# Queries' lowest part on VectorE, placement matmuls released part by part, all placed rows copied by ScalarE, and a first batch of six heads instead of eight

**Trace summary.** The page is one execution under the profiler, slowest core; times in us unless marked ns, Lnnn a source line. Parts: engine busy times, 40 slices in busy tenths (PEclk is TensorE's granted clock), DMA queues, the critical chain, the costliest instruction groups (busy, mean ns, idle before and its releaser), DMA issues.

```text
span 110.2 us, 3016 instructions; the slowest of 8 cores (107.2 to 110.2 us)
## 1 busy us (share of the span) xinstructions
PE 96.6 (88%) x1114; PEld 58.5 (53%) x1114; DVE 74.8 (68%) x228; ACT 58.4 (53%) x114; POOL 54.4 (49%) x158
## 2 busy tenths in 40 slices
PE   4998996989499897999996999987999989799960
PEld 4997463245136552364644545545444734499750
DVE  5884498998396989997897698896831120373651
ACT  4013472340293796656786466784656996302530
POOL 6679089952203423935755155585493453305020
PEclk9999999999966999999999999999999999999999
DMA  2975424554533320000000000000000000000002
GB/s 62 191 228 145 70 59 139 180 167 137 118 118 115 91 70 6 0 8 0 1 7 0 2 3 6 2 0 7 1 0 6 2 0 0 6 0 0 6 0 95
DMA packets 4545, 5.64 MB, mean 51 GB/s; under 512 B 1100, under 2 KB 2876, under 8 KB 4532
## 3 DMA queue, kind: packets, MB, share of 16 engines
q1 hardware_dynamic: 4028, 4.68, 16.1%
q10 hardware_dynamic: 504, 0.79, 2.2%
HBM read 2.07 MB, written 0.26 MB: 21 GB/s over the span
## 4 chain that ended last, share of the span: by engine, by line
PE 63%; ACT 8%; SPq 8%; issue 7%; DMA 6%; DVE 5%; POOL 1%; ACTq 0%; POOLq 0%; DVEq 0%
PE acc L1108 16%; PE scores L1140 13%; PE scores L1005 9%; SPq L403 8%; PE shared L942 7%; DMA ka<-k_parts 6%; PE scores L942 4%; PE shared L1117 4%; ACT probs L670 3%; DVE masked_scores L810 2%; PE acc L1055 2%; DVE part_max L778 1%; ACT oT L661 1%; PE scores L957 1%; PE scores L1204 1%
## 5 line engine op out<-in xcount | busy, mean ns | idle before, releaser
L670 ACT ACTIVATE probs<-scores 128x512 f32<-128x512 f32 x72 | 39.5, 598 | 18.4 <-PE scores L1140 18.2
L549 POOL TENSOR_SCALAR_AFFINE_SELECT probs<-probs 128x128 f32<-128x128 f32 (+1 forms) x72 | 20.0, 284 | 29.2 <-ACT probs L670 29.0
L1005 PE MATMUL scores<-ka,qa 128*64 128x512 bf16 (+3 forms) x192 | 27.6, 337 | 4.1 <-DMA ka<-k_parts 1.6
L1140 PE MATMUL scores<-qa,ka 128*64 128x512 bf16 (+7 forms) x256 | 27.6, 295 | 0.0
L1108 PE MATMUL acc<-probs,va 128*32 128x512 f32 (+7 forms) x256 | 19.4, 413 | 0.4 <-ACT probs L670 0.4
L1140 PEld LDWEIGHTS scores<-qa,ka 128*64 128x64 bf16 x256 | 12.3, 110 | 9.5 <-ACT probs L670 5.8
L1005 PEld LDWEIGHTS scores<-ka,qa 128*64 128x64 bf16 x192 | 10.1, 112 | 12.3 <-issue 4.1
L803 DVE TENSOR_REDUCE first_max<-scores 128x1 f32<-128x512 f32 x24 | 15.1, 683 | 1.3 <-PE scores L1005 1.1
L778 DVE TENSOR_REDUCE part_max<-scores 128x1 f32<-128x512 f32 (+1 forms) x18 | 11.5, 685 | 4.1 <-PE scores L1005 1.9
L810 DVE CUSTOM_DVE_ANT_0 masked_scores<-scores,later_keys 128x512 bf16<-128x512 f32 (+3 forms) x24 | 11.7, 487 | 2.6 <-PE scores L1005 2.6
L810 DVE CUSTOM_DVE_ANT_0 masked_scores<-scores,later_keys,first_max 128x512 bf16<-128x512 f32 (+3 forms) x24 | 13.1, 548 | 0.2
(11 more groups left out here) (155 smaller groups left out, 127.0 us busy)
## 6 DMA issues: line engine op xcount, KB each, us to landing
ka<-k_parts SPq DMA_DIRECT2D x9, 96.0 KB
ka<-k_parts ACTq DMA_DIRECT2D x5, 128.0 KB
qa<-q_parts SPq DMA_DIRECT2D x9, 64.0 KB
x<-x_keys SPq DMA_DIRECT2D x2, 256.0 KB, 3.6
ka<-k_parts SPq DMA_DIRECT2D x4, 128.0 KB
qa<-q_parts SPq DMA_DIRECT2D x9, 48.0 KB
wr<-w_rest SPq DMA_DIRECT2D x1, 256.0 KB
x<-x_own SPq DMA_DIRECT2D x1, 256.0 KB, 5.3
```

The costliest lines, as they stand in the source:

```text
L549: g.affine_select(out=cols, in_=cols, compare_op=ALU.is_ge, fill=0.0, base=OWN, pattern=[[0, len(places)], [1, P]], channel_multiplier=-1) ...
L670: s.activation(probs[:, n % PSLOTS, :], banks_of_second[BANK_OF[n]][:, :], ACT.Exp, scale=SCALE).then_inc(exp_done, 1)
L1005: last = mm(bank[P * e:P * e + P, at:at + n], qa[:, 2 * p + e, P * j:P * j + P], ka[:, 2 * p + e, k0:k0 + n], start=at == 0 or not ends, s ...
L1140: last = mm(banks_of_second[BANK_OF[n]][P * e:P * e + P, at:at + count], ka[:, h, k0:k0 + P], qa[:, h, q0:q0 + count], start=True, stop=True)
```

**Starting point.**

| | before |
| --- | --- |
| time, median of 3 runs | 111.13 us (110.07 to 113.34) |
| time of the profiled execution | 111.93 us |
| span of its slowest core (core 4) | 110.2 us |
| spans of all cores | 107.2 to 110.2 us |
| TensorE matmul busy | 96.6 us (88%) |
| VectorE busy | 74.8 us (68%) |
| ScalarE busy | 58.4 us (53%) |
| GpSimd busy | 54.4 us (49%) |
| shares of the chain that ended last | PE 63%, ACT 8%, SP's DMA issues 8%, issue 7%, DMA 6%, DVE 5% |

**Computes.**

```python
# x: (4, 1024, 128); 16 heads of 8 features
def attention(x, W_qkv, W_out):              # called on _layernorm(x)
    qkv = jnp.einsum('bsd,ndh->bnsh', x, W_qkv)
    q, k, v = jnp.split(qkv, 3, axis=-1)
    attn = jnp.einsum('bnqh,bnkh->bnqk', q, k) * head_dim ** -0.5
    attn = jax.nn.softmax(attn + causal_mask, axis=-1)
    out = jnp.einsum('bnqk,bnkh->bnqh', attn, v).reshape(B, -1, S)
    return jnp.einsum('bds,nhd->bsd', out, W_out)

x = x + attention(_layernorm(x), W_qkv, W_out)
x = x + ffn(_layernorm(x))                   # r * (square(relu(xk @ W_k)) @ W_v), r = sigmoid(xr @ W_r)
```

**Patch.** VectorE subtracts the lowest part of the queries beside that of the second half of the keys; GpSimd keeps only that of the first half of the keys. A placement's three matmuls each wait for their own part, where the first of them waited for the lowest. ScalarE copies all six placed blocks (VectorE copied two), and issues six part copies of the first batch (five before), two behind block 3, one behind block 4 and three behind block 5. The first batch holds heads 2 to 7 and the second heads 8 to 15 (2 to 9 and 10 to 15 before), and GpSimd clears their rows in the same portions. In `FILL` chunks 9, 10 and 11 move ahead of `before 1` and the values; ScalarE copies the second half of the values behind the two exponentials of the extra query, and VectorE reads that query's scores behind chunks 9 and 10.

```diff
--- before.py
+++ after.py
@@ -61,10 +61,12 @@
 RING = 3
 PSLOTS = 24
 SEL_HEADS = 2
-BATCHES = ((2, 10), (10, 16))
-CLEARED = ((0, 4), (4, 10), (10, 16))
+BATCHES = ((2, 8), (8, 16))
+CLEARED = ((0, 4), (4, 8), (8, 16))
 ROW_DMAS = 2 + 2 * PARTS * PARTS
-COPIED_BY_ACT = (1, 1, 0), (1, 1, 1), (1, 1, 2), (1, 2, 1), (1, 2, 2)
+COPIED_BY_ACT = (1, 1, 0), (1, 1, 1), (1, 1, 2), (1, 2, 0), (1, 2, 1), (1, 2, 2)
+
+COPIES_BEHIND = {3: 2, 4: 1, 5: 3}
 
 
 CHUNKS_OF_PAIR = [[(4, 0, 512, 0)], [(5, 0, 512, 0)], [(6, 0, 512, 0)], [(7, 0, 512, 0)], [(3, 0, 512, 0)],
@@ -134,8 +136,8 @@
 
 FILL = ([("rows", b) for b in range(4)]
         + [("first", 0), ("first", 1), ("rows", 4), ("first", 2), ("first", 3), ("rows", 5)]
-        + [("first", f) for f in range(4, 8)] + [("before", 0), ("first", 8), ("before", 1), "values", ("first", 9), "max"]
-        + [("first", f) for f in range(10, AHEAD)])
+        + [("first", f) for f in range(4, 9)] + [("before", 0), ("first", 9), ("first", 10), "max", ("before", 1)]
+        + [("first", 11), "values"] + [("first", f) for f in range(12, AHEAD)])
 
 FP_AT = {}
 _f = AHEAD
@@ -292,14 +294,13 @@
         mid_ready = sem("mid_ready")
         xn_by_pool = sem("xn_by_pool")
         lo_ready = sem("lo_ready")
-        last_lo_ready = sem("last_lo_ready")
+        lo_by_dve = sem("lo_by_dve")
         v_full = sem("v_full")
         v_ready = sem("v_ready")
         w_sum_ready = sem("w_sum_ready")
         q_blocks_ready = sem("q_blocks_ready")
         sel_full = sem("sel_full")
         sel_by_act = sem("sel_by_act")
-        sel_by_dve = sem("sel_by_dve")
         whole_step = sem("whole_step")
         mix_ready = sem("mix_ready")
         b_full = sem("b_full")
@@ -350,8 +351,6 @@
                   (k_parts, slice(HALF, S), bank1[1]))
 
         placed = [(s, h, half) for s, half in ((1, 0), (0, 0), (1, 1)) for h in range(SEL_HEADS)]
-        by_dve = (1, 3)
-
         before_by_dve = ("max 0", "max 1", "max", "bias", "out", "over the sum", "features", "x1", "less its mean",
                          "squares", "variance")
         LN1_DVE, LN1_ACT, LN1_POOL = ((0, 1), (4, 5)), (2, 6), (3, 7)
@@ -381,9 +380,19 @@
 
         def wait_placed(eng, last):
 
-            if last >= by_dve[0]:
-                eng.wait_ge(sel_by_dve, sum(b <= last for b in by_dve))
-            eng.wait_ge(sel_by_act, sum(b not in by_dve for b in range(last + 1)))
+            eng.wait_ge(sel_by_act, last + 1)
+
+        def wait_part(eng, side, n, half):
+
+            block = 2 * half if side else 1
+            if n < 2:
+                eng.wait_ge((hi_ready, mid_ready)[n], block + 1)
+            elif block == 0:
+                eng.wait_ge(lo_ready, 1)
+            else:
+                eng.wait_ge(lo_by_dve, block)
+                if block == 2:
+                    eng.wait_ge(lo_ready, 1)
 
         def max_copies(p):
 
@@ -428,14 +437,11 @@
             for r, (first, end) in enumerate(BATCHES):
                 sp.wait_ge(cleared_by_pool, 2 * (r + 1))
                 load_mask_rows(first, end, qk_in[r])
-                for n, part_ready in enumerate((hi_ready, mid_ready, lo_ready)):
+                for n in range(PARTS):
                     for side in range(2):
                         if r == 0 and all((side, n, m) in COPIED_BY_ACT for m in range(PARTS)):
                             continue
-                        if r == 0 and n < 2:
-                            sp.wait_ge(part_ready, 3 if side else 2)
-                        elif r == 0:
-                            sp.wait_ge(*((last_lo_ready, 1) if side else (lo_ready, 2)))
+                        wait_part(sp, side, n, 1)
                         for m in range(PARTS):
                             if r or (side, n, m) not in COPIED_BY_ACT:
                                 copy_part(sp, r, side, n, m)
@@ -488,11 +494,11 @@
             pool.wait_ge(rest_in, 5 * 16)
             g.tensor_copy(later_own[:, :], later_own_in).then_inc(filled, 1)
 
-            for n, (dst, cols, _) in enumerate(blocks[:2]):
-                pool.wait_ge(mid_ready, n + 1)
-                g.tensor_tensor(dst[:, 2, cols], rest[:, n, :], dst[:, 1, cols], ALU.subtract).then_inc(lo_ready, 1)
-
-            pool.wait_ge(lo_ready, 2)
+            dst, cols, _ = blocks[0]
+            pool.wait_ge(mid_ready, 1)
+            g.tensor_tensor(dst[:, 2, cols], rest[:, 0, :], dst[:, 1, cols], ALU.subtract).then_inc(lo_ready, 1)
+
+            pool.wait_ge(lo_ready, 1)
             g.memset(va[:, :, :, H:H + 1], 1.0).then_inc(filled, 1)
             g.memset(va[:, :, :, H + 1:VW], 0.0).then_inc(filled, 1)
             pool.wait_ge(filled, 7)
@@ -629,28 +635,25 @@
                 s.activation(va[:, :, 4 * u:4 * u + 4, 0:H].rearrange("p n i h -> p i n h"),
                              acc[:, :].rearrange("p (i n h) -> p i n h", n=N, h=H), ACT.Copy).then_inc(v_ready, 1)
 
+            act.wait_ge(cleared_by_pool, 2)
+            copies = iter(COPIED_BY_ACT)
             for b in range(len(placed)):
-                if b not in by_dve:
-                    copy_placed(b)
-                if b == 2:
-                    act.wait_ge(cleared_by_pool, 2)
-                    act.wait_ge(mid_ready, 3)
-                    for m in range(PARTS):
-                        copy_part(act, 0, 1, 1, m)
-            act.wait_ge(last_lo_ready, 1)
-            for m in range(1, PARTS):
-                copy_part(act, 0, 1, 2, m)
+                copy_placed(b)
+                for _ in range(COPIES_BEHIND.get(b, 0)):
+                    side, n, m = next(copies)
+                    wait_part(act, side, n, 1)
+                    copy_part(act, 0, side, n, m)
             act.wait_ge(q_blocks_ready, 1)
             s.activation(w_sum_col[:, :], shared[:, D:D + 1], ACT.Copy).then_inc(w_sum_ready, 1)
             s.activation(w_sum[:, :], shared[:, 0:D], ACT.Copy).then_inc(shared_read, 1)
             copy_values(0)
-            copy_values(1)
             copy_max(0)
 
             wait_before(act, "bias")
             for u in range(2):
                 s.activation(b_probs[:, HALF * u:HALF * u + HALF], bank2[1 + u][:, :], ACT.Exp, scale=SCALE,
                              bias=b_bias[:, 0:1]).then_inc(b_exp, 1)
+            copy_values(1)
 
             def read_acc(u):
                 act.wait_ge(sets_done, SETS * (u + 1))
@@ -747,13 +750,9 @@
                 v.tensor_tensor(rest[:, n, :], bank[:, :], dst[:, 0, cols], ALU.subtract).then_inc(rest_done, 1)
                 dve.wait_ge(rest_done, n + 1)
                 v.tensor_copy(dst[:, 1, cols], rest[:, n, :]).then_inc(mid_ready, 1)
-            dst, cols, _ = blocks[2]
-            dve.wait_ge(mid_ready, 3)
-            v.tensor_tensor(dst[:, 2, cols], rest[:, 2, :], dst[:, 1, cols], ALU.subtract).then_inc(last_lo_ready, 1)
-            for b in by_dve:
-                dve.wait_ge(sel_full, b + 1)
-                v.tensor_copy(placed_into(b), bank2[b % RING][0:PRODUCT_ROWS, :]).then_inc(sel_by_dve, 1)
-
+                if n:
+                    dve.wait_ge(mid_ready, n + 1)
+                    v.tensor_tensor(dst[:, 2, cols], rest[:, n, :], dst[:, 1, cols], ALU.subtract).then_inc(lo_by_dve, 1)
 
             dve.wait_ge(rest_in, 5 * 16)
             dve.wait_ge(shared_full, USE["W"] + 1)
@@ -869,9 +868,8 @@
             dve.wait_ge(filled, 3)
             for f in range(AHEAD):
                 first_pass_read(f)
-                if f == CHUNKS - 1:
-                    work_on_before("scores 0")
-                    work_on_before("scores 1")
+                if f in (CHUNKS, CHUNKS + 1):
+                    work_on_before(f"scores {f - CHUNKS}")
             for n in range(STEPS):
                 for f in FP_AT[n]:
                     first_pass_read(f)
@@ -972,13 +970,10 @@
                 src, cols = ((q_parts, slice(0, Q)), (k_parts, slice(HALF * half, HALF * half + HALF)))[side]
                 if b == 0:
                     pe.wait_ge(sel_in, 16)
-                if side and half:
-                    pe.wait_ge(last_lo_ready, 1)
-                else:
-                    pe.wait_ge(lo_ready, (2, 1)[side])
                 if b >= RING:
                     wait_placed(pe, b - RING)
                 for n in range(PARTS):
+                    wait_part(pe, side, n, half)
                     last = mm(bank2[b % RING][0:PRODUCT_ROWS, :], sels[:, side, h, n, :], src[:, n, cols],
                               start=n == 0, stop=n == PARTS - 1)
                 last.then_inc(sel_full, 1)
```

**Estimate beforehand.** The prediction took the first batch's landing, ahead of chunk 9, as the bound: 2.3 us sooner less 1.3 us given back, 1.0 us in all, carried to the end. It forecast 110.1 us, range 108.7 to 111.5 us.

**Effect.** The kernel now needs 5.0% more time.

The changed kernel takes 115.99 us (median; 115.67 to 117.16) against 111.13 us: ratio 1.050, 95% interval 1.044 to 1.056. It is slower, outside the range that was forecast and on the other side. The profiled execution took 115.93 us, with spans of 110.9 to 114.1 us.

What follows compares the result with a forecast made beforehand.

Steps and rivals of the forecast that it cites:

- land 2.3 us sooner, at 27.0 us: At the first batch's landing: a quarter fewer bytes and one copy off SP's queue start chunk 9 2.3 us sooner, near 27.0 us.
- ScalarE was even quicker than forecast: Ahead of chunk 9: ScalarE, copying every placed block and issuing three copies behind the last, ends near 25.1 us.
- About 2 us were allowed for it: From the end of ScalarE's issues near 25.1 us to the first batch's landing: about 2 us.
- long enough: TensorE's wait ahead of chunk 9 stays long enough for its clock to fall; no length given.
- VectorE's idle time ahead of chunk 9: VectorE's idle 1.86 us before the batch lands shrinks to near 1 us.
- again: TensorE's clock, granted at 0.84 on average to 40 us before, is expected to fall again; no cost in us given.
- The moved work was forecast to give back 1.3 us: Behind chunk 9: about 2.7 us of moved scores and values, with little room on TensorE, takes 1.3 us off the gain.
- The strongest way to the other side: Chunk 9 only 1 us sooner because ScalarE issues late, all 2.7 us of moved work on the path: 112.8 us.
- part-by-part placement gains little: In the placements: waiting part by part gains little, since placing still begins when TensorE is done with the values.
- the larger second batch is still needed late enough: At the second batch: though larger now, it is needed long after it lands; no size given.

**Why the prediction was wrong.**

The main cause of the 4.9 us is the order of TensorE's work. The change moved the extra query's second scores and the values from ahead of the first chunk that needs the batch (chunk 9) to behind it. With the old order put back alone the kernel took 111.3 us, as much as before (ratio 1.003); with the new order alone in the old kernel it took 116.8 us (ratio 1.052). Of the 4.9 us, 3.25 are the clock of TensorE, which fell while TensorE had nothing to do: with its gap filled by 14 throwaway products the clock stayed up, and the kernel took 112.74 us. The rest, about 1.6 us, is the moved work behind the wait. The batch of six heads, the lowest part on VectorE, the part-by-part placement and ScalarE's copies are no part of the loss.

**The batch was forecast to land 2.3 us sooner, at 27.0 us. It did not.** Chunk 9 started at a median of 28.5 us over the cores (28.2 before, 28.7 with the old order put back). ScalarE was even quicker than forecast: on the slowest core its last issue was over at about 23.4 us instead of 25.1. The term that failed is the one from there to the landing. About 2 us were allowed for it, and no measured row stood behind that figure; it was 5.1 us, and a last copy in the kernel before had already counted 6.09 us from its issue. In that time the next batch was under way: SP started it at 23.33 us, while ScalarE's last copies were being issued. With SP held back from the second batch until the first had landed, and the order still the new one, chunk 9 started at a median of 26.2 us, sooner than forecast, the 5.1 us were 2.9 us on the same core, and the kernel took 113.2 us. So traffic of the next batch held up the landing by 2.3 us. The Trainium skill's page "DMA: Bandwidth & Descriptors", in "Queues, rings and completion order", says that a DMA engine takes turns between the queues that have work for it. The 2.3 us between these two runs agree with that; which of the second batch's transfers did it, its mask rows or its part copies, was not tried.

How much of this the smaller batch is worth stays open. In the kernel before, too, the second batch started right behind the last copy of the first (at 23.95 us on the same core), and that kernel was not run with the second batch held. Nor did a quarter fewer bytes take a quarter less time: from 24 to 26 us the same core moved 167 GB/s before and 139 GB/s after, with its DMA engines busy for about half of the time in both (0.50 and 0.47).

**The wait of TensorE was forecast to stay "long enough" for the clock to fall, and no length was worked out.** On the slowest core TensorE had run out of work at 24.87 us (the short mask product from 24.48 us for 0.39), so that even a landing at 27.0 us would have left 2.1 us idle; at 28.64 us it was 3.8 us, against 0.52 us on the same core before. VectorE's idle time ahead of chunk 9 was forecast near 1 us, and was 4.17 us. The forecast named the moved work as work given back, but did not subtract it from what covers the wait.

**The clock was forecast to fall "again", and its cost was put at nothing. This step failed most.** That was read from the slowest core of before, where the mean of 29.4 to 40 us was 0.84. Six of the eight cores had a mean clock of 1.000 over the whole span. After the change every core fell: on the slowest the clock was granted in full until past 27 us, although TensorE had been idle since 24.87, then 0.50 of it, its 1.2 GHz level, until near 38 us. The moved products took 2.08 us each instead of 1.12 and 1.16. With the gap filled, which kept the clock at the 2.4 GHz level, the kernel took 112.74 us: the low clock was worth 3.25 us, two thirds of the loss. The page "TensorE: Matmul & The Clock Gate" of the Trainium skill, under "HAM oscillation — how this bites in real kernels", tells of the same course: TensorE waits for a DMA, is throttled to half rate, and starts its next work slow. The trace agrees, at 0.50.

**The moved work was forecast to give back 1.3 us.** That was too little even at the full clock: from chunk 9 to the second pass it took 2.1 us before, 4.2 us with the gap filled, which is 2.0 us more, and 7.6 us on the slowest core of the changed kernel. No working was given for the 1.3; the moved products by themselves come to 2.7 us. At the full clock the loss that is left over before is 1.55 us, the moved work with the unchanged landing.

**The strongest way to the other side was named at 112.8 us:** a landing only 1 us sooner, and all 2.7 us of moved work on the path. The run with the gap filled measured 112.74 us, but the agreement is luck: its landing gained nothing, and its moved work cost 2.0 us. What this way left out is the clock, 3.25 us more.

That part-by-part placement gains little was not tried by itself; with the old order put back, all of the rest together came to 1.003 of before. That the larger second batch is still needed late enough was right where it was put to the test: with it held back by some 3 us and the old order, the kernel took 108.71 us, about 2% less than before.

**What to carry to other kernels.**

Work that a unit does while it waits for a transfer is free; ahead of moving it behind the wait, subtract it from what covers the wait, and ask what an idle TensorE does to its clock. When a transfer is made smaller, look at what else is under way while it lands: here the smaller batch by itself gained nothing, and with the next one held back and the old order the kernel took 108.7 us. Whether the holding alone would have done it for the larger batch was not tried. Read the clock and the wait on every core, not on the slowest alone: it was the one that already had the fault.

**What the runs showed of the hardware.**

A useless filler can be worth its time: with 30 throwaway products ahead of chunk 9 it started 3.1 us later than in the changed kernel (medians over the cores), and the kernel still took 0.8 us less; the mean clock was 0.993 to 1.000 on every core. A wait well under 3.8 us could cost the clock too: with the old order put back, TensorE waited 1.4 to 2.0 us, and four of the eight cores ended with a mean clock of 0.982 to 0.984, the other four with 1.000; core 2 lost it with a wait of 1.38 us, while core 3 kept it with 1.81 us. With the second batch held as well there was no wait, and the mean clock was 0.993 to 1.000 on every core. What decides between the cores that lost it and those that kept it stays open.
